# Causal attention probabilities zeroed by GpSimd in place of mask matmuls, and norms handed on in pieces

## The diff under test

The masked part of the scores is no longer touched in the attention steps. GpSimd's `affine_select` sets the masked entries of the diagonal blocks of probs to zero after the exponentials (step "hide"), and "pv" waits for that. Masks in the row maxima of stage P stay. The statistics of a norm run piece by piece as their inputs come; root, bias and finish become steps of their own in ORDER; the transposes go tile by tile in place of feature half by feature half; the final norm reads a copy in SBUF made by ScalarE; x_ln has a buffer of its own, so its load no longer waits for the second norm. ORDER is rearranged for this.

```diff
-        x_ln = xh
+        x_ln = sb("x_ln", [P, NT, D])
...
-                steps += [("A", "st", st)] if st < NS else []
+                steps += [("A", "st", st), ("A", "hide", st)] if st < NS else []
...
-            steps_of("Aload_ctx Bproj.0 Bproj.1 Bln2_stat Bk2") + attend(0, 1) + steps_of("Fnew Ffin_stat") + attend(1, 2)
-            + steps_of("Bln2_norm") + attend(2, 4) + steps_of("Ffin_norm")
-            + steps_of("Bln2T Pload_p Bq2 Bv2") + attend(4, 5) + steps_of("Bmax2.0")
-            + attend(5, 6) + steps_of("Bmax2.1") + attend(6, 7) + steps_of("Bmax2.2")
-            + attend(7, 8) + steps_of("Bmax2.3 Bsplit2") + attend(8, 9) + steps_of("Pln1_stat")
-            + attend(9, 10) + steps_of("Bnegm2 Pln1_norm") + attend(10, 11) + steps_of("Bst2.0 Bst2.1 Pln1T BtokT Pq Bpv2.0 Bpv2.1 Bst2.2 Bst2.3 Bnorm2.0 Bnorm2.1")
+            attend(0, 1) + steps_of("Pload_p Aload_ctx Bproj.0 Bln2_stat.0") + attend(1, 2) + steps_of("Bproj.1 Bln2_stat.1 Bln2_rstd Fnew Bv2") + attend(2, 3)
+            + steps_of("Bln2_norm Ffin_stat.0 Ffin_stat.1 Ffin_rstd") + attend(3, 4)
+            + steps_of("Bln2T Ffin_norm") + attend(4, 5) + steps_of("Bq2 Bmax2.0 Pln1_stat.0 Ffinish.0")
+            + attend(5, 6) + steps_of("Bmax2.1 Pln1_stat.1 Ffinish.1") + attend(6, 7) + steps_of("Bmax2.2 Pln1_stat.2 Ffinish.2")
+            + attend(7, 8) + steps_of("Ffinish.3 Bmax2.3 Bsplit2 Pln1_stat.3 Pln1_rstd") + attend(8, 9)
+            + attend(9, 10) + steps_of("Bnegm2 Bbias_b") + attend(10, 11) + steps_of("Pln1_norm Pln1T Bst2.0 Bst2.1 Pq Bpv2.0 Bpv2.1 Bst2.2 Bst2.3 Bnorm2.0 Bnorm2.1")
             + attend(11, 12) + steps_of("Bpv2.2 Bnorm2.2 Bpv2.3 Bnorm2.3")
-            + attend(12, 13) + steps_of("Pk Pprepare.0 Pstack0") + attend(13, 14) + steps_of("Bproj2.0 Bproj2.1 Bln3_stat Aprepare.1") + attend(14, 15) + steps_of("Bln3_norm")
-            + attend(15, 18) + steps_of("Pstack1 Pload_rest Btable_gelu Pv.0 Bln3T Pv.1 Bff1.0"))
+            + attend(12, 13) + steps_of("Pk Pprepare.0 Pstack0") + attend(13, 14) + steps_of("Bproj2.0 Bln3_stat.0") + attend(14, 15) + steps_of("Bproj2.1 Bln3_stat.1") + attend(15, 16) + steps_of("Bln3_rstd Bln3_norm Aprepare.1 BtokT")
+            + attend(16, 18) + steps_of("Bbias_c Pstack1 Pload_rest Btable_gelu Pv.0 Bln3T Pv.1 Bff1.0"))
...
-            ORDER += steps_of(f"Bff2.{t}") + maxes(at, hi)
+            ORDER += steps_of(f"Bff2.{t} Bpsn_stat.{t}") + maxes(at, hi)
...
-        for text, more in (("BxT Bpsn_stat", 1), ("Broute", 2), ("Bpsn_norm Btok BrouteT", 0), ("BpsnT", 1),
-                           ("Brouted Bra.0 Binn_stat", 1), ("Bra.1 Binn_norm", 1), ("BinnT Aload_x", 0), ("Brb.0", 1),
-                           ("Brb.1", 1), ("Bu.0", 2), ("Psplit Bu.1 Pnegm", 0)):
+        for text, more in (("Bpsn_rstd BxT Btok", 1), ("Broute Bpsn_norm", 2), ("BrouteT BpsnT", 0),
+                           ("Brouted Bra.0 Binn_stat Binn_rstd", 1), ("Bra.1 Binn_norm", 1), ("BinnT Aload_x", 1), ("Brb.0", 1),
+                           ("Brb.1", 1), ("ActxT Bu.0 Psplit Bu.1 Pnegm Ak2", 0)):
...
-        ORDER += steps_of("Bn.0 Bn.1 Abias_a Aready ActxT")
+        ORDER += steps_of("Aready Bn.0 Bn.1 Abias_a")
...
+            def hide(b, st):
+                kb = st % NT
+                pool.wait_ge(S["exp_done"], n("exp_done", b, 2 * st + 2))
+                block = probs[:, st % 2, :, kb * P:kb * P + P]
+                pool.affine_select(out=block, in_=block, compare_op=ALU.is_ge, fill=0.0, base=0,
+                                   pattern=[[0, HG], [1, P]], channel_multiplier=-1).then_inc(S["hidden"], 1)
...
+            def new_out(b, _):
+                for i in range(2):
+                    ps = full(act, now, ("new", i))
+                    act.activation(y_sb[:, 2 * i:2 * i + 2, :], ps[:, :].rearrange("p (t d) -> p t d", t=2), ACT.Copy)\
+                       .then_inc(S["new_out"], 1)
...
-                    for f in range(NF):
-                        ps = free(pe, now, b, (use, f))
-                        for t in range(NT):
-                            if f == 0:
-                                pe.wait_ge(S[ready], n(ready, b, t + 1))
-                            last = pe.transpose(ps[:, t * P:t * P + P], src[:, t, f * P:f * P + P], ident[:, :])
-                        last.then_inc(filled(now, (use, f)), 1)
+                    ps = [free(pe, now, b, (use, f)) for f in range(NF)]
+                    for t in range(NT):
+                        pe.wait_ge(S[ready], n(ready, b, t + 1))
+                        for f in range(NF):
+                            last = pe.transpose(ps[f][:, t * P:t * P + P], src[:, t, f * P:f * P + P], ident[:, :])
+                            if t == NT - 1:
+                                last.then_inc(filled(now, (use, f)), 1)
...
                     for i in range(2):
-                        pe.matmul(ps[:, i, 0:T - kb * P], k_st[64 * i:64 * i + SA_KM, m, kb * P:kb * P + P],
-                                  q_st[64 * i:64 * i + SA_KM, m, kb * P:T], start=True, stop=False)
-                    for s in range(2):
-                        for i in range(2):
-                            rows, cols_s = slice(64 * i, 64 * i + 64), slice(64 * s, 64 * s + 64)
-                            last = pe.matmul(ps[:, i, cols_s], mask_bf[rows, s, :], halves_bf[rows, s, cols_s],
-                                             start=False, stop=(s == 1))
+                        last = pe.matmul(ps[:, i, 0:T - kb * P], k_st[64 * i:64 * i + SA_KM, m, kb * P:kb * P + P],
+                                         q_st[64 * i:64 * i + SA_KM, m, kb * P:T], start=True, stop=True)
...
-                pe.wait_ge(S["exp_done"], n("exp_done", b, 2 * st + 2))
+                pe.wait_ge(S["hidden"], n("hidden", b, st + 1))
```

More of the change, by code:

```diff
@@ L230, in build @@
             at = hi
-        ORDER += steps_of("Bn.0 Bn.1 Abias_a Aready ActxT")
+        ORDER += steps_of("Aready Bn.0 Bn.1 Abias_a")
         ORDERS = {"fill1": (
-            steps_of("Pload_p Aload_ctx Aload_x") + attend(0, 3) + steps_of("Pln1_stat") + attend(3, 4)
+            steps_of("Pload_p Aload_ctx Aload_x") + attend(0, 3) + steps_of("Pln1_stat.0 Pln1_stat.1 Pln1_stat.2 Pln1_stat.3 Pln1_rstd") + attend(3, 4)
             + steps_of("Pln1_norm") + attend(4, 6) + steps_of("Pln1T Pq") + attend(6, 7) + steps_of("Pk") + attend(7, 8)
             + steps_of("Pstack0") + attend(8, 18) + steps_of("Pstack1 Aprepare.1 Pv.0 Pv.1") + maxes(0, NMAX)
-            + steps_of("Psplit Pnegm Abias_a Aready ActxT"))}
+            + steps_of("Psplit Pnegm Abias_a Aready ActxT Ak2 Av2"))}
         AHEAD = {"P": 3, "A": 2, "B": 1, "F": 0}
@@ L275, in build @@
             ("max_stacked", 64),
-            ("exp_done", len(ST_UNITS)), ("pv_used", NG * NT),
+            ("exp_done", len(ST_UNITS)), ("hidden", NS), ("pv_used", NG * NT),
             ("pv_turned", NG), ("sum_inv", NG), ("pv_divided", NG), ("att_done", NG // 2), ("x1_done", 2),
@@ L285, in build @@
             ("routeT_done", 1), ("routed_done", NT), ("tr_done", NF), ("tu_done", NF), ("rp_done", NF),
-            ("cand_done", NF), ("diff_done", NF), ("step_done", NF), ("new_done", NF), ("gained", 1),
-            ("y_done", 1),
+            ("cand_done", NF), ("diff_done", NF), ("step_done", NF), ("new_done", NF), ("new_out", 2), ("gained", NT),
+            ("y_done", NT),
         ]:
@@ L312, in build @@
             "innT": [(("innT", f), ("inn_done", f + 1)) for f in range(NF)],
-            "new": [(("new", i), ("fin_norm", 2 * i + 2)) for i in range(2)],
+            "new": [(("new", i), ("new_out", i + 1)) for i in range(2)],
         }
@@ L492, in load_p @@
                     return
[L494 to L497, removed]
+                sp.wait_ge(S["h1"], n("h1", b, 0))
                 sp.dma_start(x_ln[:, :, :], x_v[b[0] + b[1]]).then_inc(S["x_in"], 16)
@@ L631, in bias @@
                 return step
-            def finish(b, _):
-                pool.wait_ge(S["fin_norm"], n("fin_norm", b, NT))
-                for t in range(NT):
[L637 to L644, removed]
@@ L646, in _, with finish @@
-            run(pool, now, {**{f"{ln}_stat": root(ln) for ln in NORMS},
+            def finish(b, t):
+                pool.wait_ge(S["fin_norm"], n("fin_norm", b, t + 1))
+                pool.tensor_tensor(y_sb[:, t, :], y_sb[:, t, :], gout_row[:, :], ALU.mult).then_inc(S["gained"], 1)
+                pool.wait_ge(S["gained"], n("gained", b, t + 1))
+                pool.tensor_tensor(y_sb[:, t, :], y_sb[:, t, :], bout_row[:, :], ALU.add).then_inc(S["y_done"], 1)
+                if t == NT - 1:
+                    pool.wait_ge(S["y_done"], n("y_done", b, NT))
+                    pool.dma_start(out_v[b[0] + b[1]], y_sb[:, :, :]).then_inc(S["y_stored"], 16)
@@ L647, in _ @@
+            def hide(b, st):
[4 more added lines that the diff above has]
+                                   pattern=[[0, HG], [1, P]], channel_multiplier=-1).then_inc(S["hidden"], 1)
```

(21 more changed lines are left out.)

## The program it belongs to

```python
def _L0_xattn_ref(x, cond, ...):              # D, H, DFF = 256, 16, 1024
    x = x + _self_attn(layer_norm(x, g1, b1), Wqkv, Wproj_sa, bproj_sa)   # causal, 16 heads of 16
    x = x + _cross_attn(layer_norm(x, g2, b2), cond, Wq_ca, Wkv_ca, Wproj_ca, bproj_ca)
    h = layer_norm(x, g3, b3)
    h = gelu(h @ Wff1 + bff1) @ Wff2 + bff2
    return x + h

def _L1_xattn_ref(prev_states, input_tokens, ...):
    tok = input_tokens @ W_proj + b_proj
    attn = softmax(prev_states @ tok.T / sqrt(D))
    routed = attn @ tok
    ps_n = _ln(prev_states, g_state, beta_state)
    in_n = _ln(routed, g_input, beta_input)
    concat = concatenate([ps_n, in_n])
    u = sigmoid(concat @ W_u + b_u)
    r = sigmoid(concat @ W_r + b_r)
    cand = tanh(concatenate([r * ps_n, in_n]) @ W_n + b_n)
    return _ln((1 - u) * prev_states + u * cand, g_out, beta_out)

x = _L0_xattn_ref(x, ctx_768, ...)
return _L1_xattn_ref(x, ctx_768, ...)
```

## The kernel as it stood

| what | value |
|---|---|
| median of three runs | 2417.61 us (2406.71 to 2417.78) |
| the profiled execution, and its span | 2416.78 us, 2415.1 us |
| TensorE (PE) busy | 2223.5 us, 92% |
| VectorE (DVE), ScalarE (ACT), GpSimd (POOL) busy | 1402.0, 987.9 and 347.4 us |
| mean granted TensorE clock | 0.948 |
| mask matmuls in the attention steps (L1177) | 2048, busy 126.8 us, mean 199 ns |
| score matmuls in the attention steps (L1172) | 1024, busy 199.0 us, mean 412 ns |
| transposes (L1060) | 640, busy 121.7 us, idle before them 68.0 us |
| exponentials on ScalarE (L734) | 512, busy 331.9 us, mean 702 ns |

### One profiled run, no edit

The page is one execution under the profiler, slowest core; times in us unless marked ns, Lnnn a source line. Parts: engine busy times, 40 slices in busy tenths (PEclk is TensorE's granted clock), DMA queues, the critical chain, the costliest instruction groups (busy, mean ns, idle before and its releaser), DMA issues.

```text
span 2415.1 us, 36966 instructions
## 1 busy us (share of the span) xinstructions
PE 2223.5 (92%) x14784; PEld 1331.7 (55%) x14784; DVE 1402.0 (58%) x2828; ACT 987.9 (41%) x1649; POOL 347.4 (14%) x463
## 2 busy tenths in 40 slices
PE   5889999999999999999999999999999999999876
PEld 2355556564555656456574655657465565746453
DVE  4366557475665746566575665657566564754432
ACT  1425153443525444352544535354352534435231
POOL 1000021202002120200212011020201202020201
PEclk7679999999999999999999999999999999999987
DMA  6313021030301203030130203012030311200000
GB/s 186 105 36 88 12 75 40 28 81 26 91 10 64 53 21 88 21 97 10 43 75 21 88 12 101 14 39 79 21 88 12 88 27 38 71 21 1 18 1 9
DMA packets 82475, 120.72 MB, mean 50 GB/s; under 512 B 15360, under 2 KB 38080, under 8 KB 82304
## 3 DMA queue, kind: packets, MB, share of 16 engines
q1 hardware_dynamic: 80000, 109.96, 16.7%
q0 software_dynamic: 2304, 8.39, 1.0%
HBM read 75.32 MB, written 41.94 MB: 49 GB/s over the span
## 4 chain that ended last, share of the span: by engine, by line
PE 73%; DVE 16%; ACT 5%; issue 2%; POOL 1%; DVEq 1%; SPq 1%; DMA 0%; ACTq 0%; POOLq 0%
PE bank L1308 11%; PE bank L1071 7%; PE acc L1189 6%; PE bank L1241 5%; PE bank L1228 5%; DVE negm L895 4%; PE wide L1126 4%; PE wide L1172 4%; DVE stats L847 3%; PE bank L1256 3%; PE wide L1200 3%; PE bank L1060 3%; PE bank L1147 3%; PE bank L1246 3%; PE bank L1260 2%; PE bank L1257 2%
## 5 line engine op out<-in xcount | busy, mean ns | idle before, releaser
L734 ACT ACTIVATE probs<-wide 128x1024 f32<-128x1024 f32 (+3 forms) x512 | 331.9, 702 | 308.6 <-PE wide L1177 306.7
L895 DVE TENSOR_REDUCE negm<-wide 128x2 f32<-128x768 f32 (+3 forms) x352 | 384.4, 1121 | 34.9 <-PE wide L1134 31.4
L618 POOL TENSOR_TENSOR rstd<-ve,neg_half 128x4 f32<-128x4 f32 x96 | 101.0, 1052 | 2026.8 <-DVE ve L852 2026.8
L1172 PE MATMUL wide<-q_st,k_st 50*128 50x512 f32 (+3 forms) x1024 | 199.0, 412 | 23.2 <-ACT probs L734 17.9
L1189 PE MATMUL acc<-probs,v_sa 128*32 128x512 f32 (+3 forms) x2048 | 197.0, 458 | 8.1 <-DVE weighed_sb L926 8.1
L1126 PE MATMUL wide<-k_st,q_st 48*128 48x128 f32 (+3 forms) x1024 | 183.1, 411 | 19.0 <-DMA k_st<-d_k 9.7
L1172 PEld LDWEIGHTS wide<-q_st,k_st 50*128 50x128 f32 x1024 | 104.2, 190 | 163.0 <-ACT probs L734 81.9
L1060 PE MATMUL bank<-ident,xh 128*128 128x128 f32 x640 | 121.7, 308 | 68.0 <-DVE xh L863 65.9
L902 DVE TENSOR_REDUCE negm<-bank 128x8 f32<-128x512 f32 x128 | 82.3, 685 | 153.5 <-PE bank L1147 153.5
L1126 PEld LDWEIGHTS wide<-k_st,q_st 48*128 48x128 f32 x1024 | 90.5, 199 | 116.5 <-issue 72.9
L1256 PE MATMUL bank<-wff_hi,gT_hi 128*128 128x256 f32 x512 | 149.2, 291 | 0.0
(11 more groups left out here) (163 smaller groups left out, 4163.5 us busy)
## 6 DMA issues: line engine op xcount, KB each, us to landing
q_st<-d_q SPq DMA_DIRECT2D x192, 128.0 KB, 3.3
k_st<-d_k SPq DMA_DIRECT2D x192, 128.0 KB, 3.6
d_q<-parts SPq DMA_DIRECT2D x64, 256.0 KB, 2.0
d_k<-parts SPq DMA_DIRECT2D x64, 256.0 KB, 2.0
xh<-in_x_dram SPq DMA_DIRECT2D x16, 512.0 KB, 4.0
xs<-in_x_dram SPq DMA_DIRECT2D x16, 512.0 KB, 3.9
out_dram<-gates POOLq DMA_DIRECT2D x16, 512.0 KB, 3.4
gates<-in_L_xattn_Wff_dram SPq DMA_DIRECT2D x2, 1024.0 KB, 6.9
```

The costliest lines, as they stand in the source:

```text
L734: act.activation(probs[:, st % 2, 2 * pr:2 * pr + 2, kb * P:T], ps[:, :, 0:T - kb * P], ACT.Exp, scale=ATT_SCALE).then_inc(S["exp_done"], 1)
L895: dve.tensor_reduce(negm[:, qb, h:h + 2 * per].rearrange("p (m e) -> p e m", e=2), ps[:, :, 0:per * w].rearrange("p a (h w) -> p a h w", w ...
L1172: pe.matmul(ps[:, i, 0:T - kb * P], k_st[64 * i:64 * i + SA_KM, m, kb * P:kb * P + P], q_st[64 * i:64 * i + SA_KM, m, kb * P:T], start=Tru ...
```

## Expected

TensorE, busy for 92% of the span, was taken to bound the kernel. From 2418 us, 46 for the masks and 27 for the norms come off and 10 for the GpSimd link is added: some 2355 us, range 2300 to 2400 us.

## Timing with the edit

The edit saved 2.4% of the run time.

The changed kernel takes 2356.69 us (2354.53 to 2362.41 in four runs) against 2416.96 us before (2406.71 to 2417.78 in four); the ratio is 0.9764, with a 95% interval of 0.9732 to 0.9795. The page of the kernel after: its span, the engines' busy times, and the groups that answer to those in the table of before (line, engine, operands, count, busy, mean ns, idle before and its releaser).

The account below looks back on a forecast made before the run.

Parts of the forecast that it names:

- The masks' slots on TensorE: Attention steps: removing mask matmuls frees 0.24 us a step, at most 61 us; 0.18 us taken, 46 us in all.
- The norms: Norms: statistics in pieces, more work between root and scaling, and tile-by-tile transposes remove about two thirds of 41 us, 27 us.
- the wait of the transposes for scaled tiles: TensorE at the norms: 7.7 us in three batches, 2.6 us a batch, 41 us over sixteen; taken as the norms' share.
- The link from the exponentials over GpSimd: Attention steps: weighing now waits for GpSimd's selects after the exponentials; costs about 10 us in sum.
- its bound: GpSimd's zeroing of four diagonal blocks: at most about 1.2 us, from 0.30 us for a 128x128 select.
- only the first and last batches pay for the link: In the loop other work of some microseconds separates nearly all steps; only tight first and last batches pay, about 10 us.
- The way to the other side: Selects queue behind GpSimd's bias groups or in close steps; weighing waits 0.6 us in 256 steps, 154 us; slower: 0.07.

## Review

### Why the prediction came out right, though two of its terms were wrong

- **The main cause of the outcome is the norms' statistics in pieces, and not the masks.** With the mask matmuls left on TensorE and the new order of steps, the kernel took 2410.9 us without the pieces, which is the time of before (ratio 1.0001), and 2361.5 us with them, both with the old transposes; with the new transposes it took 2404.8 us without and 2369.8 us with the pieces. The whole change took 2356.7 us: exchanging the masks for GpSimd's zeroing added only some 13 us to a gain of some 43 us. No run has the pieces in the old order, so what they would bring without the new one is open.
- **The sum held, and in part by luck.** Forecast was 2355 us, and 2356.7 us was measured. That TensorE bounds the kernel held as well. But the norms brought 15.5 us more than forecast and GpSimd's link cost some 16.7 us more, and nothing in the prediction ties these two errors together. Other orders of taking the change apart give other shares, as the zeroing alone shows below.
- **The masks' slots on TensorE, forecast at 46 us: right in kind, a little large.** Taking the mask matmuls out, with nothing in their place, brought 39.8 us (2369.8 to 2330.0 us). Reading the slots by start times and not by busy time was right; busy time would have said 126.8 us.
- **The norms, forecast at 27 us: too small, at 42.5 us measured (2412.3 to 2369.8 us).** The step that failed is that the wait of the transposes for scaled tiles, taken at 2.6 us a batch, was held to be all that the norms cost. With the masks back and the norms' part kept, TensorE's idle time fell by 28.8 us, near the forecast; the rest is busy time, as less of the work ran at 1.2 GHz (251 to 208 us by estimate from the granted clock). The gate matmuls behind the norm of the routed tokens went from 55.4 us busy (mean 1016 ns) to 33.5 us (648 ns). The pieces alone, on the old transposes, cut 18.3 us of idle time and 31.2 us of busy time.
- **The part of the norms' change that was credited was partly the wrong one.** The forecast named pieces, order and transposes together. The order alone, with the buffer of its own and the copy in SBUF, measured no gain (2410.9 us), and the transposes by tile none that can be told beside the pieces.
- **The link from the exponentials over GpSimd, forecast at 10 us: too small, at 26 or 27 us (2330.0 to 2356.7 us).** The zeroing is shorter than its bound, 0.66 us against 1.2 us. What failed was the claim that only the first and last batches pay for the link: in every batch the weighing of step 8 waited some 1.5 us for a zeroing that stood behind a norm's root in GpSimd's queue, 21.8 us in all. Putting the root behind the zeroing removed that wait, but TensorE then waited for VectorE's scaled tiles, and the time stayed at 2354.2 us. What the link costs apart from this one order on GpSimd is not settled.
- **The way to the other side was real.** The forecast gave some 2500 us for selects that queue behind GpSimd's other work. The zeroing put into the old kernel, order unchanged, took 2531.2 us, with 105.2 us of waiting for GpSimd and the granted clock down from 0.948 to 0.919. Moving only GpSimd's own steps gave back 60 us of that (2470.8 us). So the zeroing is a gain only beside the rest of the change.

### What to carry to other kernels

Before crediting a change to what left the bounding engine's queue, run its parts alone: here equal idle times before and after hid one part's gain of 29 us and another part's new waits of 22 us. Price a wait of TensorE by more than its length: what the pieces took away was 18 us of idle time and 31 us of busy time, as more of the work ran at 2.4 GHz. But look in the trace which waits the lower clock follows: the one of 1.5 us for GpSimd stood in three batches with the clock up. Take statistics as inputs arrive, so that only the last piece stands between an input and a norm's root. A step added to an in-order engine can cost what stands ahead of it in the queue, and not only its own length: 0.66 us of zeroing waited behind roots and bias groups, and made the kernel 5% slower in the old order, of which GpSimd's order was half.

### What was not expected of the hardware

- The granted clock fell to 0.50 at some 1013.8 us with no wait of TensorE longer than 0.53 us in the 3 us before, and ahead of the wait of 1.67 us that stands beside it. In the kernel with the zeroing alone, 2048 matmuls fewer left TensorE's busy time nearly as it was (2223.5 to 2218.9 us), as the clock took back what the slots gave.
- VectorE's four scalings of the first norm took 2.77 us beside GpSimd's bias group in the changed kernel, where they took 1.34 us in the kernel before with no GpSimd work beside them; the group's mean went from 424 to 713 ns, that of the bias instructions only from 727 to 764 ns. The run that moved only GpSimd's steps in the old order shows it by itself: there the bias group came beside the same scalings, and their mean went from 406 to 761 ns, the bias instructions' from 727 to 751 ns. The Trainium skill, in "SBUF — State Buffer", section "SBUF: two separate sides", says that GpSimd and some of VectorE's instructions share a pair of ports under an exclusive lock, and that the other one is fully blocked meanwhile. The doubling on VectorE agrees; by the small change on GpSimd it was VectorE that did most of the waiting here.
